# Weighted sums of an attention kernel: three rounds into two banks each, or four rounds into a pair of mixed banks

**Profiler page.** One profiled execution on the slowest core, in us unless ns is written; L12 is line 12 of the kernel. 1 busy time (PEld: TensorE's weight loads), 2 busy tenths in 40 slices (PEclk: granted clock), 3 DMA queues, 4 the chain that ended last, 5 costly groups with the idle time before them and its releaser, 6 DMA issues. The chain is left out here.

```text
span 409.4 us, 7069 instructions
## 1 busy us (share of the span) xinstructions
PE 333.9 (82%) x2094; PEld 229.1 (56%) x2094; DVE 256.7 (63%) x909; ACT 167.3 (41%) x368; POOL 155.5 (38%) x175
## 2 busy tenths in 40 slices
PE   6659899898986879873879999999968869999920
PEld 2238555554445469741357565754444369999910
DVE  3747776877548827633486668775375317777825
ACT  2422255544542338710103463535411137877700
POOL 3223221216415307761102102047657705666640
PEclk9967899999999769987897999999989969999985
DMA  7535034440000323303223354401001422333218
GB/s 244 191 84 143 4 83 150 105 136 22 20 7 22 85 52 97 89 19 104 65 58 83 82 178 98 160 15 41 26 33 47 98 59 69 89 85 91 71 57 265
DMA packets 32741, 35.06 MB, mean 86 GB/s; under 512 B 6313, under 2 KB 23214, under 8 KB 32704
## 3 DMA queue, kind: packets, MB, share of 16 engines
q1 hardware_dynamic: 27600, 27.58, 24.3%
q0 software_dynamic: 3520, 6.35, 4.6%
q10 hardware_dynamic: 1584, 0.67, 0.7%
HBM read 17.60 MB, written 9.50 MB: 66 GB/s over the span
## 5 line engine op out<-in xcount | busy, mean ns | idle before, releaser
L533 POOL DMA_INDIRECT expert_out<-yo,rows_at x62 | 61.0, 984 | 47.7 <-DVE yo L1311 40.7
L602 ACT ACTIVATE probs<-ps_s 103x512 f32<-103x512 f32 (+1 forms) x96 | 56.3, 597 | 55.7 <-PE ps_s L852 54.7
L517 POOL DMA_INDIRECT routed<-pay,slot x48 | 48.2, 1004 | 57.9 <-DVE slot L1264 46.9
L1143 DVE TENSOR_REDUCE negm<-ps_a 128x4 f32<-128x308 f32 x128 | 54.4, 471 | 20.5 <-PE ps_a L832 19.1
L958 PE MATMUL ps_d<-ones 128*128 128x512 bf16 x184 | 48.2, 420 | 4.6 <-POOL rows_at L472 3.0
L851 PE MATMUL ps_s<-qs,ks 128*103 128x512 f32 (+1 forms) x96 | 45.8, 477 | 2.0 <-ACT augT L595 1.2
L832 PE MATMUL ps_a<-ks,qs 128*128 128x308 f32 x128 | 40.5, 355 | 5.9 <-DVE negm L1143 5.6
L689 ACT ACTIVATE probs<-fws 128x512 f32 (+1 forms) x62 | 33.6, 548 | 17.8 <-DVE meta L1287 13.3
L852 PE MATMUL ps_s<-augT,aug 128*103 128x512 f32 (+1 forms) x96 | 38.7, 403 | 0.0
L477 POOL TENSOR_SCALAR ve<-mv 128x4 f32<-128x4 f32 x16 | 4.1, 257 | 89.3 <-DVE mv L1091 89.3
L958 PEld LDWEIGHTS ps_d<-ones 128*128 128x128 bf16 x184 | 19.4, 108 | 29.8 <-issue 9.4
(11 more groups left out here) (179 smaller groups left out, 626.7 us busy)
## 6 DMA issues: line engine op xcount, KB each, us to landing
qs<-qhl SPq DMA_DIRECT2D x128, 64.0 KB, 2.0
fws<-f_in SPq DMA_DIRECT2D x8, 384.0 KB, 4.6
fws<-f_in SPq DMA_DIRECT2D x8, 321.0 KB, 4.1
xt<-routed SPq DMA_DIRECT2D x32, 65.0 KB, 1.8
yin<-expert_out SPq DMA_DIRECT2D x8, 256.0 KB, 4.4
probs<-routed SPq DMA_DIRECT2D x30, 65.0 KB, 1.8
x<-x_in SPq DMA_DIRECT2D x4, 256.0 KB, 7.5
probs<-expert_out SPq DMA_DIRECT2D x4, 256.0 KB, 5.0
```

The costliest lines, as they stand in the source:

```text
L517: pool.indirect_dma_start(out=routed[l], out_offset=bass.IndirectOffsetOnAxis(ap=slot[c][:, t:t + 1], axis=0), in_=pay[c][:, t, :], in_off ...
L533: pool.indirect_dma_start(out=expert_out[l], out_offset=bass.IndirectOffsetOnAxis(ap=rows_at[j % SHORT][:, :], axis=0), in_=yo[j % SHORT][ ...
L602: nc.scalar.activation(probs[0:KSIZE[j], s, :], ps_s[(NS * n + s) % SCORE_BANKS][0:KSIZE[j], :], ACT.Exp, scale=SCALE).then_inc(exp_ok, 1)
L1143: nc.vector.tensor_reduce(negm[:, i, g * HPG:(g + 1) * HPG], a[:, 0:GK].rearrange("p (h k) -> p h k", h=HPG), AX.X, ALU.max, negate=True). ...
```

**Timings so far.**

| what | value |
|---|---|
| median of three runs | 411.18 us |
| the profiled execution, its own time | 411.17 us |
| its span in the profile | 409.4 us |
| PE busy | 333.9 us (82%) |
| DVE busy | 256.7 us (63%) |
| ACT busy | 167.3 us (41%) |
| POOL busy | 155.5 us (38%) |
| chain of work that ended last | PE 33%, DVE 8%, DMA 3%, issue 2%, POOL 2%, ACT 1% |
| L866 `ps_n` and `ps_d` matmuls | 25.6 and 25.0 us busy, 192 each |

**Computes.**

```python
q = (x @ Wq).reshape(B, Nq, H, hd).transpose(0, 2, 1, 3)      # H 16, hd 8
kv = (context @ Wkv).reshape(B, Nkv, 2, H, hd).transpose(2, 0, 3, 1, 4)
attn = jnp.einsum('bhqd,bhkd->bhqk', apply_rope(q), apply_rope(k)) * scale
attn = jax.nn.softmax(attn, axis=-1)
out = jnp.einsum('bhqk,bhkd->bhqd', attn, v)
return out.transpose(0, 2, 1, 3).reshape(B, Nq, C) @ Wo + bo
```

**Modification.** The two banks become `ps_pair[0]` and `ps_pair[1]`. In `ps_pair[0]` columns 0 to 15 of each group's 32 hold the numerators of heads 0 and 1, and columns 16 to 31 their denominators; it sums row tiles 0 and 1. In `ps_pair[1]` columns 16 to 31 hold the numerators of heads 2 and 3 and columns 0 to 15 their denominators; it sums row tiles 1 and 2. The weights for the four (half, row tile) rounds lie in `sums_of`, whose denominator halves GpSimd fills once. ACT copies `ps_pair[0]` twice, scaled by a 0/1 column `side`, after row tile 1 (step 10 of the batch instead of 13); DVE adds `ps_pair[1]` to both after row tile 2. Denominators then lie with the halves of a group swapped, which `recip_den` undoes in two instructions. Separate `yo` buffers give way to memory of `kr1` and `maski`.

```diff
+HALF = 16
+SUMS = [(0, 0), (0, 1), (1, 1), (1, 2)]
-    ... "weigh0": 5, "weigh1": 9, "weigh2": 13, "sums": 13, "den": 15, "widen": 15,
+    ... "weigh0": 5, "weigh1": 9, "weigh2": 13, "sums0": 10, "sums": 13, "den": 15, "widen": 15,
-    (0, 3): {"bias": 39, "weigh2": 48, "sums": 48, ...
+    (0, 3): {"bias": 39, "weigh2": 48, "sums0": 46, "sums": 48, ...
...
-        vb = sb("vb", [P, KT, NB, D])
+        sums_of = sb("sums_of", [P, len(SUMS), NB * GROUPS, 32])
-        yo = [sb(f"yo{i}", [P, D]) for i in range(SHORT)]
+        yo = [kr1[:, 0:D], kr1[:, D:2 * D], *(maski[:, :, :].rearrange("p t k -> p (t k)")[:, i * D:(i + 1) * D].bitcast(F32) for i in range(2))]
-        ps_n = pb("ps_n")
-        ps_d = pb("ps_d")
+        ps_pair = [pb("ps_pair0"), pb("ps_pair1")]
...
+            def denominator_columns():        # GpSimd, once, after set_up
+                for t, (half_of, j) in enumerate(SUMS):
+                    kk = KSIZE[j]
+                    cols = slice(HALF * (1 - half_of), HALF * (2 - half_of))
+                    last = nc.gpsimd.tensor_copy(sums_of[0:kk, t, :, cols], bcast(hmv[0:kk, j, HALF * half_of:HALF * (half_of + 1)], 1, NB * GROUPS))
+                last.then_inc(s_sides, 1)
...
             def mask_values(j):               # GpSimd; layer 2 alike on DVE
-                nc.gpsimd.tensor_tensor(vb[0:kk, j, :, :]..., ALU.mult).then_inc(s_vb, 1)
+                for t, (half_of, of) in enumerate(SUMS):
+                    if of == j:
+                        cols = slice(HALF * half_of, HALF * (half_of + 1))
+                        last = nc.gpsimd.tensor_tensor(sums_of[0:kk, t, :, cols], vtmp[j][0:kk, :].rearrange("p (q c) -> p q c", c=32)[:, :, cols],
+                                                       bcast(hmv[0:kk, j, cols], 1, NB * GROUPS), ALU.mult)
+                last.then_inc(s_vb, 1)
...
-            def copy_nd(n):
-                act.wait_ge(pv_ok, KT * (n + 1))
+            def take_pair0(n):
+                act.wait_ge(pv_ok, KT * n + 2)
                 if n:
                     act.wait_ge(att_ok, n)
-                nc.scalar.activation(dens[:, :], ps_d[:, :], ACT.Copy).then_inc(nd_ok, 1)
-                nc.scalar.activation(nums[:, :], ps_n[:, :], ACT.Copy).then_inc(nd_ok, 1)
+                nc.scalar.activation(dens[:, :], ps_pair[0][:, :], ACT.Copy, scale=side[:, 1:2]).then_inc(pair0_ok, 1)
+                nc.scalar.activation(nums[:, :], ps_pair[0][:, :], ACT.Copy, scale=side[:, 0:1]).then_inc(pair0_ok, 1)
...
             def weigh(n, j):
...
                     if n:
-                        pe.wait_ge(nd_ok, 2 * n)
+                        pe.wait_ge(pair0_ok, 2 * n)
+                if j == 1 and n:
+                    pe.wait_ge(nd_ok, 2 * n)
                 kk = KSIZE[j]
-                for bank, lhs in ((ps_n, lambda g: vb[0:kk, j, b, 32 * g:32 * g + 32]), (ps_d, lambda g: hmv[0:kk, j, :])):
-                    for g in range(GROUPS):
-                        last = nc.tensor.matmul(bank[32 * g:32 * g + 32, :], lhs(g), probs[0:kk, j * GROUPS + g, :],
-                                                start=j == 0, stop=j == KT - 1)
+                for t, (half_of, of) in enumerate(SUMS):
+                    if of == j:
+                        for g in range(GROUPS):
+                            last = nc.tensor.matmul(ps_pair[half_of][32 * g:32 * g + 32, :], sums_of[0:kk, t, b * GROUPS + g, :], probs[0:kk, j * GROUPS + g, :],
+                                                    start=j == half_of, stop=j == half_of + 1)
                 last.then_inc(pv_ok, 1)
...
+            def join_pairs(n):                # DVE, at "sums", behind that step's maxima
+                dve.wait_ge(pair0_ok, 2 * n + 2)
+                dve.wait_ge(pv_ok, KT * (n + 1))
+                nc.vector.scalar_tensor_tensor(dens[:, :], ps_pair[1][:, :], side[:, 0:1], dens[:, :], ALU.mult, ALU.add).then_inc(nd_ok, 1)
+                nc.vector.scalar_tensor_tensor(nums[:, :], ps_pair[1][:, :], side[:, 1:2], nums[:, :], ALU.mult, ALU.add).then_inc(nd_ok, 1)
...
             def recip_den(n):
-                link(nc.vector.tensor_scalar(rd[:, :, :], ps_t[...][:, :, :, 0], 1e-30, None, ALU.max))
+                turned = ps_t[:, :].rearrange("p (q s h d) -> p q s h d", s=2, h=2, d=HD)
+                in_order = rd[:, :, :].rearrange("p t (g s h) -> p (t g) s h", g=GROUPS, s=2)
+                for s in range(2):
+                    last = nc.vector.tensor_scalar(in_order[:, :, s, :], turned[:, :, 1 - s, :, 0], 1e-30, None, ALU.max)
+                link(last)
```

More of the change, by code:

```diff
@@ L62 @@
 C_HMV = C_HM + HPG
-C_U = C_HMV + KT * 32
+C_SIDE = C_HMV + KT * 32
+C_U = C_SIDE + 2
 C_DESC = C_U + P
@@ L83 @@
     "results": -30, "stats": -26, "normalise": -25, "bias": 9, "turn": -22, "project": -20, "high": -19, "low": -19,
-    "split": -3, "augment": -2, "weigh0": 5, "weigh1": 9, "weigh2": 13, "sums": 13, "den": 15, "widen": 15,
+    "split": -3, "augment": -2, "weigh0": 5, "weigh1": 9, "weigh2": 13, "sums0": 10, "sums": 13, "den": 15, "widen": 15,
     "rden": 17, "output": 18, "stats2": 19, "normalise2": 23, "turn2": 23, "router": 25, "route_exp": 26, "ranks": 28,
@@ L97 @@
              "slots": 50.2},
-    (0, 3): {"bias": 39, "weigh2": 48, "sums": 48, "den": 49, "widen": 49, "rden": 50, "output": 51, "stats2": 51.2,
+    (0, 3): {"bias": 39, "weigh2": 48, "sums0": 46, "sums": 48, "den": 49, "widen": 49, "rden": 50, "output": 51, "stats2": 51.2,
              "normalise2": 52, "turn2": 52, "router": 53, "route_exp": 53, "ranks": 54, "scatter0": 55, "scatter1": 55, "scatter2": 55,
@@ L104 @@
              "slots": 50.2},
-    (1, 3): {"weigh2": 48, "sums": 48, "den": 49, "widen": 49, "rden": 50, "output": 51, "stats2": 51.2, "normalise2": 52,
+    (1, 3): {"weigh2": 48, "sums0": 46, "sums": 48, "den": 49, "widen": 49, "rden": 50, "output": 51, "stats2": 51.2, "normalise2": 52,
              "turn2": 52, "router": 53, "route_exp": 53, "ranks": 54, "scatter0": 55, "scatter1": 55, "scatter2": 55, "scatter3": 55,
@@ L177, in two_layers @@
         hm = cst[:, C_HM:C_HM + HPG]
+        side = cst[:, C_SIDE:C_SIDE + 2]
         hmv = cst[:, C_HMV:C_HMV + KT * 32].rearrange("p (j c) -> p j c", j=KT)
@@ L279, in two_layers @@
         ps_t = pb("ps_t")
-        ps_n = pb("ps_n")
-        ps_d = pb("ps_d")
+        ps_pair = [pb("ps_pair0"), pb("ps_pair1")]
         up_bank = [*ps_s, *ps_a[2:], ps_t]
-        down_bank = [ps_n, ps_d]
+        down_bank = ps_pair
         vtmp = yin[0]
@@ L309, in two_layers @@
         sc_full, exp_ok, pv_ok, nd_ok = sem("sc_full"), sem("exp_ok"), sem("pv_ok"), sem("nd_ok")
+        pair0_ok, s_sides = sem("pair0_ok"), sem("s_sides")
         rdx_ok = sem("rdx_ok")
@@ L492, in mask_values @@
                     pool.wait_ge(ld_c, 16)
-                nc.gpsimd.tensor_tensor(vb[0:kk, j, :, :].rearrange("p b (g c) -> p (b g) c", g=GROUPS), vtmp[j][0:kk, :].rearrange("p (q c) -> p q c", c=32),
-                                        bcast(hmv[0:kk, j, :], 1, NB * GROUPS), ALU.mult).then_inc(s_vb, 1)
+                for t, (half_of, of) in enumerate(SUMS):
[4 more added lines that the diff above has]
+                last.then_inc(s_vb, 1)
             def add_q(n):
@@ L534, in put_tiles @@
                         out=expert_out[l], out_offset=bass.IndirectOffsetOnAxis(ap=rows_at[j % SHORT][:, :], axis=0),
-                        in_=yo[j % SHORT][:, :], in_offset=None, bounds_check=last_row, oob_is_err=False).then_inc(f_put[l][j % SHORT], 16)
+                        in_=yo[j % SHORT], in_offset=None, bounds_check=last_row, oob_is_err=False).then_inc(f_put[l][j % SHORT], 16)
             for l in range(LAYERS):
@@ L544, in _ @@
                         set_up()
+                        denominator_columns()
                     for j in range(KT):
@@ L733, in _ @@
                         copy_augT(n0 + b)
-                    for b in due(l, "sums", k):
-                        copy_nd(n0 + b)
+                    for b in due(l, "sums0", k):
+                        take_pair0(n0 + b)
                     for b in due(l, "widen", k):
@@ L860, in weigh @@
                         pe.wait_ge(s_vb, KT * (l + 1))
+                    if n == 0:
+                        pe.wait_ge(s_sides, 1)
                     if n:
-                        pe.wait_ge(nd_ok, 2 * n)
+                        pe.wait_ge(pair0_ok, 2 * n)
+                if j == 1 and n:
+                    pe.wait_ge(nd_ok, 2 * n)
                 kk = KSIZE[j]
-                for bank, lhs in ((ps_n, lambda g: vb[0:kk, j, b, 32 * g:32 * g + 32]), (ps_d, lambda g: hmv[0:kk, j, :])):
-                    for g in range(GROUPS):
-                        last = nc.tensor.matmul(bank[32 * g:32 * g + 32, :], lhs(g), probs[0:kk, j * GROUPS + g, :],
-                                                start=j == 0, stop=j == KT - 1)
+                for t, (half_of, of) in enumerate(SUMS):
```

(19 more changed lines are left out.)

**After the run.** New time over old: 1.0222, so slower.

| | kernel before | kernel after |
|---|---|---|
| median | 410.54 us (4 runs, 409.58 to 411.57) | 421.09 us (4 runs, 416.87 to 423.55) |
| ratio to before | 1 | 1.0222, 95% interval 1.014 to 1.0305 |
| profiled execution, its own time | 411.17 us | 423.55 us |
| its span | 409.4 us | 421.7 us |
| mean granted clock over the span | 0.912 | 0.880 |

A forecast was written before the change was run, and what follows sets the result against it. TensorE was taken to bound attention. Shorter sums give 14.8 us and DVE's joins with ACT's copies take back 6.4 us, leaving 8.4 us: 411.2 - 8.4 = 402.8 us, range 398.0 to 408.0 us.

The forecast's parts named there:

- TensorE bounds attention: In attention TensorE is busy 16.9 to 17.4 us of an 18 us batch, DVE 13.6 to 14.1, ACT 7.9 to 9.0.
- Six rounds become four, 14.8 us less on TensorE: Weighted sums: two rounds fewer a batch at 0.93 us each, 1.85 us less TensorE work, 14.8 us over eight batches.
- Nearly all on the path: The chain of waits runs through the weighted sums, so nearly all 14.8 us taken off TensorE would shorten the kernel.
- DVE and ACT take back 0.8 us a batch, 6.4 us in all: Eight batches: maxima queued behind DVE's joins and waits from ACT's moved copies together cost 0.8 us each, 6.4 us.
- the strongest way to the other side: Joins waiting in DVE's order stall maxima 2 us or more a batch; about 414 us; 0.05 for slower by over 0.5%.
- The clock was taken as full throughout: TensorE's busy time in attention, 16.9 to 17.4 us a batch, was given at the full clock; no slow-clock cost was included.
- ACT's copies at step 10: ACT's two copies, 0.6 us each, move to step 10 beside the turned maxima's copy; estimated 0.4 us wait a batch.

**Why the prediction was wrong.**

A round is four matmuls that add one row tile to one bank; a join is the DVE instruction that adds the second bank to what ACT copied from the first. The main cause of the slower time: the change gives DVE two joins a batch (0.75 and 0.74 us) and puts them, with their wait for the last round, into DVE's list ahead of the previous batch's choice of experts. The choice begins by reading the router's logits, which frees one of the three banks in which TensorE makes score tiles for DVE's maxima, and further maxima stand behind it. TensorE therefore stood idle for 2.03 us at once in layer 1 and 3.20 us in layer 2, and for 1.24 and 2.56 us where it needed the outcome of the choice, and its clock fell to half during or behind these waits (0.92 in the mean of attention, where it had been 0.98). That this is enough was shown by adding two DVE instructions of about the same size (0.77 us) in that place to the kernel before: 432.5 us against 412.8 us, with nearly the same gaps (2.22 and 3.20 us). That it is needed was shown by leaving the joins out (409.0 us against 412.8 us) and by moving them one step later in DVE's list (413.9 us against 411.6 us for the kernel before, 0.6% slower, where the change as made is 2.2% slower).

Point by point:

- "TensorE bounds attention" held, with 72.3 us busy of 77.3 us in the mean of the two layers.
- "Six rounds become four, 14.8 us less on TensorE" held in work: 256 matmul rows in place of 384, and two rounds after one another still take 1.92 us at the full clock. "Nearly all on the path" did not hold. With the joins left out the kernel gained only 3.8 us of 412.8 us, and with ACT's copies also put back 2.3 us of 411.6 us. In the trace of that last kernel 14 of the 16 removed rounds, 13.0 us of work, had stood between the first and the last exponential of a layer; 5.4 us of that reappear as idle time and 5.1 us as longer instructions, at least in part through a lower clock (0.96 and 0.95 in the two layers, where it had been 0.98).
- "DVE and ACT take back 0.8 us a batch, 6.4 us in all" is the step that failed most. It compared busy sums (15.3 to 15.8 us of DVE work against 15.1 to 15.5 us of TensorE's) and took an average. What counted was the order: the choice starts 2.8 us later than before (84.70 us instead of 81.88 us, while the last round starts only 0.4 us later, at 82.17 us instead of 81.78 us), and TensorE's idle time in attention rose by 14.2 us, over twice the 6.4 us. A stall of 2 us or more behind the waiting joins was foreseen as the strongest way to the other side, at "about 414 us", with 1 chance in 20 for any slower kernel. It came, but with the choice in between, at two places a layer and not in every batch, and it was priced without the low clock that follows.
- The clock was taken as full throughout, and no term stood for it. It was 0.98 in the mean of attention before and 0.92 after, and filling the gaps with 34 useless matmuls brought 0.98 back and took the ratio to before from 1.0222 to 1.0069, about 6 us. So about 6 us of the loss is low clock.
- ACT's copies at step 10 were charged 0.4 us a batch. Waits of TensorE for exponentials of 0.79, 0.65 and 0.46 us stand in the trace of the change, and none of them with the copies put back, but moving them back with the joins left out changed nothing that can be measured (0.9911 and 0.994, intervals that overlap).

On the clock, the Trainium skill says in "TensorE: Matmul & The Clock Gate", section "What's actually happening", that TensorE's clock is gated by how busy the engine has been of late, half rate being the state it falls back to. By that rule the gaps cost twice, once while they last and once after, and the traces agree: 0.39 us for a score matmul ahead of the 2.03 us gap, 0.63 us behind it, and no fall there once the gap was filled. Not every gap of this size had that sequel: behind one of 2.00 us the kernel before kept the full clock. On the order, the Trainium skill says in "PSUM — Partial Sum Buffer", section "Engine vs sequencer instructions", that the queues of VectorE, ScalarE and GpSimd are strict FIFO. The trace agrees: the choice waits behind a join whose input is not there yet, with its own logits ready.

What stays open: why the clock falls behind a 2.0 us wait for DVE's `pay` in layer 1 of one kernel (without the joins and with ACT's copies put back: 0.50 for 6.8 us) and not behind the same 2.0 us in the kernel before (1.00 for 6.8 us). It fell there in three kernels with four rounds a batch (the change as made and the two without joins) and in none of the three with six. But it stayed at 1.00 in two others with four rounds, the one with the joins a step later and the one with the gaps filled. So fewer rounds may make the fall likelier, and do not decide it by themselves; with one trace of each kernel no run here isolates it. How the 10 us of loss divide between idle time and clock is known only as far as the gap-filling run goes, since its fillers do not match every gap. And no kernel with four rounds that gives the whole result was faster than the kernel before; the nearest is the one with the joins a step later, whose attention is 0.9 us shorter than before in layer 1 and 3.6 us longer in layer 2.

**What to carry to other kernels.**

When work moves from one engine to another, look at what stands behind it in the receiving engine's list, and what that holds (a bank, a ring slot), before comparing busy sums; an instruction that must wait belongs behind those that are ready, unless another engine is waiting for its result, as in layer 2 here (3.56 us). On an engine whose clock follows its activity, price a gap of 2 to 3 us with the chance of several microseconds at the slower rate behind it (up to 6.8 us at half clock here), and count a saving on a full engine only for what its neighbours can keep up with.

**What was not expected of the hardware.**

The clock made a kernel with more work faster: 34 bf16 matmuls of 512 columns, 8.0 us of TensorE's time, brought a time 2.2% over before (421.1 us) to 0.7% over before (415.1 us, where before took 412.8 us). The same wait of 2.0 us was followed by the full clock in one kernel and by 6.8 us of half clock in another. And two added DVE instructions a batch cost 19.7 us in the kernel with six rounds (432.5 against 412.8 us), while their own time is 16 x 0.774 = 12.4 us.
